# A graph attention layer on one core: a reordered first stage, and two jobs of the second stage swapped between VectorE and ScalarE

## The chip, the cores and the metric

The kernel runs on one core of one Trainium2 chip. The metric is the device time of one execution in microseconds (us), lower is better. PE is TensorE, DVE is VectorE, ACT is ScalarE, POOL is GpSimd, SP is SyncE.

## The reference: what is computed

There are 50,000 nodes with 128 features and 50,000 edges, sorted by destination in the input; the layer groups them by source.

```python
h = maximum(layernorm(x), 0.0)
q = (h[src] @ qW), k = (h[dst] @ kW), v = (h[dst] @ vW)      # 4 heads of 32
att = exp(clip(sum(q * k over a head), -10, 10))
att = att / (segment_sum(att, src)[src] + 1e-08)
out = x + segment_sum(att * v, src)
```

## The kernel before, in words

**First stage** (the `sort_...` functions). It goes over 49 groups `g` of 1,024 edges and, in the same steps, of 1,024 nodes. For the edges, DVE builds one-hots of the bucket of each edge (`hot`, tile `e_hot`), POOL multiplies them by a unit (`e_unit`, L550), PE counts edges per bucket with eight matmuls into `p_rank` (`complete` and `count`, L707), DVE reads the count (`count`, L594), makes ranks (`rank`) and with them two tiles `e_one` and `e_put` (`put`, L608 and L613), and PE places the edges into a table (`place`, L728). For the nodes, DVE takes statistics (L637), POOL turns them into a variance (`moments`), ACT takes `Ln` and `Exp` of it (`n_ln`, `n_rstd`), POOL makes a bias (`shift`, L574), and ACT writes eight normalised tiles (`norm`, L672). PE transposes them in two halves of four (`turn`, L739, all into the one bank `p_hT`), ACT copies each half out with a Relu (its own `turn`, L656), PE multiplies each half by the query weights (`project`, L751, both halves into the one bank `p_q`), ACT copies the first half of the result out (its `keep`, L661) and DVE the second (its `keep`, L620). SP loads `n_x` two groups ahead, and stores `n_h` and `n_q`.

The order in each engine is written out by hand and semaphores join them. What matters of it: PE in step g does `place(g-1)`, `turn(g-2, 0)`, `complete(g)` and `count(g+1)`, `project(g-2, 0)`, `turn(g-2, 1)`, `project(g-2, 1)`. The first `project` of a group needs DVE's `keep` of the group before it, the second needs ACT's `keep`. DVE in step g does `count(g)`, `keep(g-3)`, `rank(g)`, `hot(g+2)`, the statistics of g, `put(g)`. ACT begins step g with `Ln` and `Exp` for g-1.

**Between the stages** DVE squeezes the table into slots with `max` and `match_replace`; the first of four fields is squeezed before the second stage starts, half of the second field (`squeeze_early`) at its start, and the rest in between its steps (L892 to L896, in steps 8 to 167 of 256).

**Second stage** (the `attend_...` functions). It goes over 256 pairs `k` of buckets, each with up to 98 source nodes and 128 slots for edges. POOL issues two indirect DMAs per pair, which gather the rows `h[dst]` into `a_h` (L870); it may run up to eight pairs ahead, since ACT writes the indices `a_idx` eight pairs ahead. `a_hot` is the one-hot of the place of each edge in its bucket: ACT makes it in three instructions, `Abs(place - iota)` twice into `a_off` (L992) and `Relu(1 - a_off)` (L996), four pairs ahead. PE sums pair k-1 into `p_sum` (L1025), spreads the queries of pair k+2 (L1035), transposes `a_h` and `a_hot` of pair k+3 (L1043, L1046) and makes keys and values of pair k+2 (L1052). The trace gives `p_sum` the name of its bank, p_q. DVE in step k does:

```python
a_prod = keys * a_qe                  # L916, one input in PSUM
a_out  = a_mean + a_x                 # L924, pair k-2, both inputs in SBUF
a_att  = reduce(a_prod)               # L927
a_den  = p_sum denominators + 1e-8    # L932, waits for PE's sum of pair k-1
a_clip = clip(a_att)                  # L935
a_inv  = 1 / a_den                    # L938
a_mean = p_sum * a_inv                # L940
a_res  = values * exp(a_clip)         # L946; the exp is ACT's, L974
```

Of the kernel before, what the change touches and what calls it, by code (L numbers as in the profile page):

```python
# [32 lines left out]
ALU = mybir.AluOpType  # L33
# [9 lines left out]
EG = 8  # L43
# [4 lines left out]
def gnn_kernel(nc, x, src, dst, qW, kW, vW, out):  # L48
# [52 lines left out]
    with ExitStack() as ctx:  # L101
# [59 lines left out]
        t_most = sb("t_most", [128, 1])  # L161
        t_full = sb("t_full", [128, 1])
        t_bad = sb("t_bad", [128, 1])
        one_col = sb("one_col", [128, 1])
        over_i = sb("over_i", [1, 1], I32)

        n_x = sb("n_x", [128, GB, EG, D])
# [19 lines left out]
        a_q = sb("a_q", [BUCKET, DEEP, 2, D])  # L187
        a_x = sb("a_x", [BUCKET, DEEP, 2, D])
        a_hot = sb("a_hot", [SLOTS, DEEP, 2, BUCKET])
        a_off = sb("a_off", [SLOTS, 2, 2, BUCKET])  # L190
        a_T = sb("a_T", [128, 2, 4, 128])
        a_qe = sb("a_qe", [SLOTS, 2, 2, D])
        a_prod = sb("a_prod", [SLOTS, 2, 2, D])
        a_att = sb("a_att", [SLOTS, 2, 2, HEADS])
        a_clip = sb("a_clip", [SLOTS, 2, 2, HEADS])
        a_res = sb("a_res", [SLOTS, 2, 2, W])
        a_den = sb("a_den", [BUCKET, 2, 2, HEADS])
        a_inv = sb("a_inv", [BUCKET, 2, 2, HEADS])
        a_mean = sb("a_mean", [BUCKET, 2, 2, D])
        a_out = sb("a_out", [BUCKET, DEEP, 2, D])  # L200
# [106 lines left out]
        sa_exp = sem("sa_exp")  # L307
        sa_res = sem("sa_res")
        sa_sum = sem("sa_sum")
        sa_off = sem("sa_off")  # L310
        sa_den = sem("sa_den")
        sa_inv = sem("sa_inv")
        sa_mean = sem("sa_mean")
        sa_out = sem("sa_out")
# [270 lines left out]
        def sort_vector(dve):  # L585
            def hot(g):
                need(dve, se_placed, g - GB + 1)
                dve.tensor_tensor(e_hot[:, g % GB], rows_b[:], columns_of(col_b[:, EG * g:EG * g + EG], 128),  # L588
                                  ALU.is_equal).then_inc(se_hot, 1)

            def count(g):
                dve.wait_ge(se_counted, g + 1)
                need(dve, se_seen, g)
                dve.tensor_reduce(e_count[:, g % GB, :].rearrange("p (q t) -> p q t", t=2),  # L594
                                  p_rank[:].rearrange("p (q c t) -> p q t c", t=2, q=PAIRS), AX_X,
                                  ALU.max).then_inc(se_seen, 1)

            def rank(g):
                dve.wait_ge(se_seen, g + 1)
                dve.tensor_tensor(e_rank[:, g % GB, :], e_count[:, g % GB, :], mask_i[:, EG * g:EG * g + EG],  # L600
                                  ALU.bitwise_and).then_inc(se_rank, 1)
                dve.wait_ge(se_rank, g + 1)
                dve.tensor_copy(e_row[:, g % GB, :], e_rank[:, g % GB, :]).then_inc(se_row, 1)

            def put(g):
                b, at, width = g % GB, slice(EG * g, EG * g + EG), FIELDS * CAP
                dve.wait_ge(se_row, g + 1)
                dve.tensor_tensor(e_one[:], ranks_b[:], columns_of(e_row[:, b], width),  # L608
                                  ALU.is_equal).then_inc(se_one, 1)
                need(dve, se_placed, g - GB + 1)  # L610
                dve.wait_ge(se_one, g + 1)
                for x in range(2):
                    dve.tensor_tensor(e_put[:, b, :, x], e_one[:], columns_of(piece_h[:, x, at], width),  # L613
                                      ALU.mult).then_inc(se_put, 1)

            def keep(g):
                b, parts = g % GB, parts_of(g)
                dve.wait_ge(sn_q, 2 * g + 2)
                need(dve, sn_qout[b], 16 * (g // GB))
                dve.tensor_copy(n_q[0:parts, b, 4:EG, :], p_q[0:parts, :].rearrange("p (r d) -> p r d", d=D)  # L620
                                ).then_inc(sn_qv, 1)

            def step(g):
                b, ranked = g % GB, g < NG
                if ranked:
                    count(g)
                if dense(g - 3):
                    keep(g - 3)
                if ranked:
                    rank(g)  # L630
                    if g + 2 < NG:
                        hot(g + 2)
                if dense(g):
                    parts = parts_of(g)
                    dve.wait_ge(sn_x[b], 16 * (g // GB) + 16)
                    for j in range(EG):
                        last = dve.bn_stats(n_stats[0:parts, b, j, :], n_x[0:parts, b, j, :])  # L637
                    last.then_inc(sn_stats, 1)
                if ranked:
                    put(g)  # L640

            for q in range(len(SPANS) - 1):
                for g in range(SPANS[q], SPANS[q + 1]):
                    step(g)
                    if q and g == SPANS[q] + 1:
                        table_vector(dve, q - 1)
        def sort_scalar(act):
            def step(g):
# [18 lines left out]
                    act.activation(n_q[0:parts2, b2, 4:EG, :],  # L667
                                   p_q[0:parts2, :].rearrange("p (r d) -> p r d", d=D), ACT.Copy).then_inc(sn_qv, 1)

                def norm(half):  # L670
                    for j in range(4 * half, 4 * half + 4):
                        act.activation(n_h[0:parts1, b1, j, :], n_x[0:parts1, b1, j, :], ACT.Identity,  # L672
                                       bias=n_bias[0:parts1, b1, j:j + 1],
                                       scale=n_rstd[0:parts1, b1, j:j + 1]).then_inc(sn_h, 1)

                if dense(g1):
                    act.wait_ge(sn_var, 2 * g1 + 2)
                    act.activation(n_ln[0:parts1, b1, :], n_var[0:parts1, b1, :], ACT.Ln, scale=1.0 / D,
                                   bias=eps_col[0:parts1, :]).then_inc(sn_ln, 1)
                    act.wait_ge(sn_ln, g1 + 1)  # L680
                    act.activation(n_rstd[0:parts1, b1, :], n_ln[0:parts1, b1, :], ACT.Exp,
                                   scale=-0.5).then_inc(sn_rstd, 1)
                if dense(g2):
                    turn(0)
                if dense(g1):
                    need(act, sn_hout[b1], 16 * (g1 // GB))
                    act.wait_ge(sn_bias, g1 + 1)
                    norm(0)
                if dense(g2):
                    turn(1)  # L690
                    keep()
                if dense(g1):
                    norm(1)
                if dense(g2) and g2 + 3 >= NG:
                    keep_last()

            for g in range(1, ND + 3):
                step(g)
                if g in SPANS[1:-1] or g + 1 == SPANS[-1]:
                    table_scalar(act, span_of(g) - (g in SPANS))  # L700
# [3 lines left out]
        def sort_tensor(pe):  # L704
# [50 lines left out]
            def step(g):  # L755
                if 0 <= g - 1 < NG:
                    place(g - 1)
                if dense(g - 2):
                    turn(g - 2, 0)
                if g < NG:  # L760
                    pe.wait_ge(se_seen, g + 1)
                    if g + 1 not in SPANS:
# [1 line left out]
                if g + 1 < NG:  # L764
                    pe.wait_ge(se_unit, g + 2)
                    count(g + 1, g + 1 in SPANS)
                if dense(g - 2):
                    project(g - 2, 0)
                    turn(g - 2, 1)
                    project(g - 2, 1)  # L770

            pe.wait_ge(se_unit, 1)
# [102 lines left out]
        def attend_vector(dve):  # L875
# [31 lines left out]
            def step(m, b):  # L907
# [17 lines left out]
                if now:  # L925
# [1 line left out]
                    dve.tensor_reduce(a_att[:, c].rearrange("p j h -> p (j h)"),  # L927
                                      a_prod[:, c].rearrange("p j (h d) -> p (j h) d", h=HEADS),
                                      AX_X, ALU.add).then_inc(sa_att, 1)
                if before_:  # L930
                    dve.wait_ge(sa_sum, kp + 1)
                    dve.tensor_scalar(a_den[:, cp], p_prev[:, :, D:W], NORM_EPS, None, ALU.add).then_inc(sa_den, 1)  # L932
                if now:
                    dve.wait_ge(sa_att, k + 1)
                    dve.tensor_scalar(a_clip[:, c], a_att[:, c], -CLIP, CLIP, ALU.max, ALU.min).then_inc(sa_clip, 1)  # L935
                if before_:
                    dve.wait_ge(sa_den, kp + 1)
                    dve.reciprocal(a_inv[:, cp], a_den[:, cp]).then_inc(sa_inv, 1)  # L938
                    dve.wait_ge(sa_inv, kp + 1)
                    dve.tensor_tensor(a_mean[:, cp].rearrange("p j (h d) -> p j h d", h=HEADS),  # L940
                                      p_prev[:, :, 0:D].rearrange("p j (h d) -> p j h d", h=HEADS),
# [9 lines left out]

            columns(0)
            squeeze_early()
            for k in range(DEEP):
                step(0, k)
            for f, (lo, hi) in enumerate(zip(SQUEEZE, SQUEEZE[1:]), 1):
                with dve.Fori(lo, hi) as m:
                    for b in range(DEEP):
# [9 lines left out]
        def attend_scalar(act):  # L968
            def step(m, b):
                k = DEEP * m + b  # L970
                if there(k, NP):
                    need(act, sa_sum, k - 1)
                    act.wait_ge(sa_clip, k + 1)
# [8 lines left out]
                if there(kh, NP):  # L982
# [2 lines left out]

                    act.activation(a_T[:, bh % 2].rearrange("p a b -> p (a b)"), p_aT[bh % 2][:],  # L986
                                   ACT.Relu).then_inc(sa_Tc, 1)
                mh, bh, kh = later(m, b, 4, DEEP)
                if there(kh, NP):
                    need(act, sa_hot, kh - 1)  # L990
                    for j in range(2):
                        act.activation(a_off[:, bh % 2, j, :], iota_f[:], ACT.Abs, scale=-1.0,  # L992
                                       bias=place_col[:, bass.ds(2 * kh + j, 1)]).then_inc(sa_off, 1)
                    need(act, sa_sum, kh - DEEP + 1)
                    act.wait_ge(sa_off, 2 * kh + 2)
                    act.activation(a_hot[:, bh].rearrange("p a b -> p (a b)"),  # L996
                                   a_off[:, bh % 2].rearrange("p a b -> p (a b)"), ACT.Relu, scale=-1.0,
                                   bias=one_col[:]).then_inc(sa_hot, 1)
                mi, bi, ki = later(m, b, AHEAD, DEEP)
                if there(ki, NP):  # L1000
                    need(act, sa_T, ki - DEEP + 1)
# [3 lines left out]
                act.wait_ge(s_dst, f + 1)  # L1005
                act.wait_ge(s_placed, f + 1)
            filled(0)
            attend(act, step, first=-AHEAD, pauses=[(f * LOOPS // FIELDS - 1, filled) for f in range(1, FIELDS)])

        def attend_tensor(pe):  # L1010
            def slots_of(f):
# [100 lines left out]
        def _(dve):  # L1112
# [9 lines left out]
            dve.memset(zero_q[:], 0.0).then_inc(s_zero, 1)  # L1122
            dve.memset(zero_h[:], 0.0).then_inc(s_zero, 1)
            dve.memset(eps_col[:], LN_EPS).then_inc(s_zero, 1)
            dve.memset(one_col[:], 1.0).then_inc(s_zero, 1)
            dve.wait_ge(s_masks, 4)
            dve.tensor_copy(upto[:], upto_f[:]).then_inc(s_upto, 1)
            dve.wait_ge(s_iota, 2)
# [92 lines left out]
```

## Time and profile before

| | |
|---|---|
| median of 3 runs | 1014.67 us (1014.26 to 1017.09) |
| the profiled execution: its time, its span | 1013.79 us, 1012.1 us |
| busy share of the span: PE, DVE, ACT, POOL | 85%, 90%, 80%, 68% |
| first stage, handover, second stage, by the trace | to about 320 us, to 349 us, to the end |
| share of the 16 DMA engines' time in the first and second stage | about 0.75 and 0.64 |

The busy shares are means over two stages that work differently, so each stage is read by itself. Matmuls are pipelined and their ends are modelled, so a PE that is busy is not at its peak.

### The profile page before, as it was taken

To read this page: it belongs to the slowest core of one execution; us is meant where nothing else is said; L and a number is where in the kernel's file an instruction comes from. 1 tells how busy PE (TensorE), PEld (TensorE's weight loads), DVE (VectorE), ACT (ScalarE), POOL (GpSimd) and SP (SyncE) were. 2 spreads that over 40 slices of the span, in tenths; PEclk is the share of its full clock that TensorE was granted. 3 is DMA by queue.
4 is the path that set the end of the run, shared out by engine and by line. 5 is a ranking of instruction groups with operands and counts; after the bars stand their busy time and mean duration, and the time that the engine had idled before them with its cause. 6 is when DMAs were issued, how large, how long until landed. Compare 5 with 4: busy or idle time off the path is not lost.

```text
span 1012.1 us, 26844 instructions
## 1 busy us (share of the span) xinstructions
PE 863.0 (85%) x6033; PEld 734.5 (73%) x6056; DVE 913.0 (90%) x3125; ACT 807.6 (80%) x2447; POOL 686.8 (68%) x967
## 2 busy tenths in 40 slices
PE   3788788888887299999999999999999899999996
PEld 1566666666665288887888887888888788888885
DVE  8999999999997879999999999999999898888887
ACT  2788888888888288888888887888888898888884
POOL 4666666666663177777777777777777777777773
PEclk9999999999999589999999999999999999999998
DMA  3677777777774256665666666666666666666663
GB/s 110 202 252 259 257 244 254 249 261 251 248 251 185 77 152 172 170 172 166 174 168 177 166 171 161 174 169 177 167 172 169 175 172 174 174 171 171 172 176 93
DMA packets 199431, 188.66 MB, mean 186 GB/s; under 512 B 21529, under 2 KB 172433, under 8 KB 199375
## 3 DMA queue, kind: packets, MB, share of 16 engines
q1 hardware_dynamic: 182991, 154.43, 49.1%
q0 software_dynamic: 16384, 33.59, 13.6%
q8 instruction: 23, 0.38, 0.1%
q14 instruction: 33, 0.27, 0.1%
HBM read 111.04 MB, written 76.89 MB: 186 GB/s over the span
## 4 chain that ended last, share of the span: by engine, by line
issue 32%; PE 27%; POOL 21%; DVE 9%; DMA 5%; ACT 5%; POOLq 0%; ACTq 0%; DVEq 0%
POOL a_h L870 20%; PE p_q L751 9%; PE p_rank L707 8%; DMA a_h<-h_rows,a_idx 5%; PE p_hT L739 4%; ACT n_q L661 3%; PE p_tab L728 2%; DVE t_left L803 1%; DVE t_slots L801 1%; PE p_q L1025 1%; PE p_rank L1052 1%; ACT a_off L992 1%; PE p_tab L1043 1%; DVE a_out L924 1%; DVE a_att L927 1%
## 5 line engine op out<-in xcount | busy, mean ns | idle before, releaser
L870 POOL DMA_INDIRECT a_h<-h_rows,a_idx x512 | 492.1, 961 | 180.9 <-issue 149.0
L986 ACT ACTIVATE a_T<-p_tab 128x512 f32<-128x512 f32 x256 | 152.8, 597 | 64.5 <-PE p_tab L1046 56.5
L1025 PE MATMUL p_q<-a_res,a_hot 128*98 128x132 f32 x1024 | 159.1, 278 | 7.8 <-DVE a_res L946 5.6
L1025 PEld LDWEIGHTS p_q<-a_res,a_hot 128*98 128x98 f32 x1024 | 139.8, 165 | 34.9 <-DVE a_mean L940 9.4
L751 PE MATMUL p_q<-q_w,n_hT 128*128 128x128 f32 (+1 forms) x784 | 110.5, 285 | 63.5 <-ACT n_q L661 57.5
L992 ACT ACTIVATE a_off<-iota_f,place_col 128x98 f32<-128x98 f32 x512 | 161.9, 367 | 0.0
L672 ACT ACTIVATE n_h<-n_x,n_bias,n_rstd 128x128 f32<-128x128 f32 (+1 forms) x392 | 160.5, 485 | 0.3 <-POOL n_bias L574 0.3
L751 PEld LDWEIGHTS p_q<-q_w,n_hT 128*128 128x128 f32 (+1 forms) x784 | 100.0, 193 | 82.8 <-ACT n_q L661 69.2
L1035 PE MATMUL p_hT<-a_q,a_T 98*128 98x128 f32 x1024 | 157.2, 276 | 0.7 <-ACT a_T L986 0.7
L1043 PE MATMUL p_tab<-ident,a_h 128*128 128x128 f32 x512 | 104.7, 286 | 47.0 <-DMA a_h<-h_rows,a_idx 41.8
L1035 PEld LDWEIGHTS p_hT<-a_q,a_T 98*128 98x128 f32 x1024 | 136.1, 192 | 1.6 <-ACT a_T L986 1.1
L1052 PE MATMUL p_rank<-kv_w,a_T 128*128 128x256 f32 x512 | 132.6, 382 | 0.0
L1052 PE MATMUL p_tab<-kv_w,a_T 128*128 128x256 f32 x512 | 131.7, 380 | 0.0
L996 ACT ACTIVATE a_hot<-a_off,one_col 128x196 f32<-128x196 f32 x256 | 117.2, 458 | 8.8
L550 POOL TENSOR_TENSOR e_unit<-e_hot,unit_b 128x1024 bf16<-128x1024 bf16 x49 | 93.4, 1907 | 42.1 <-DVE e_hot L588 35.4
L940 DVE TENSOR_TENSOR a_mean<-p_q,a_inv 98x256 f32<-98x256 f32 x256 | 108.7, 424 | 9.1
L1043 PEld LDWEIGHTS p_tab<-ident,a_h 128*128 128x128 f32 x512 | 55.8, 142 | 74.7 <-issue 60.9
L924 DVE TENSOR_TENSOR a_out<-a_mean,a_x 98x256 f32<-98x256 f32 x256 | 106.5, 416 | 0.1
L927 DVE TENSOR_REDUCE a_att<-a_prod 128x8 f32<-128x256 f32 x256 | 105.4, 412 | 0.1
L656 ACT ACTIVATE n_hT<-p_hT 128x512 f32<-128x512 f32 (+1 forms) x98 | 58.3, 595 | 53.5 <-PE p_hT L739 53.2
L1046 PE MATMUL p_tab<-ident,a_hot 128*98 128x128 f32 x512 | 98.8, 275 | 0.1
L979 ACT ACTIVATE a_qe<-p_hT 128x256 f32<-128x256 f32 x256 | 96.4, 376 | 1.5 <-PE p_hT L1035 1.0
(121 smaller groups left out, 1572.3 us busy)
## 6 DMA issues: line engine op xcount, KB each, us to landing
a_q<-q_rows SPq DMA_DIRECT2D x256, 98.0 KB
a_x<-in_x SPq DMA_DIRECT2D x255, 98.0 KB
out<-a_out SPq DMA_DIRECT2D x255, 98.0 KB
n_x<-in_x SPq DMA_DIRECT2D x48, 512.0 KB, 4.1
h_rows<-n_h SPq DMA_DIRECT2D x48, 512.0 KB, 4.9
q_rows<-n_q SPq DMA_DIRECT2D x48, 512.0 KB, 5.6
a_h<-h_rows,a_idx POOLq DMA_INDIRECT x512
n_x<-in_x SPq DMA_DIRECT2D x1, 424.0 KB
```

Source lines behind the costliest of these rows:

```text
L672: act.activation(n_h[0:parts1, b1, j, :], n_x[0:parts1, b1, j, :], ACT.Identity, bias=n_bias[0:parts1, b1, j:j + 1], scale=n_rstd[0:parts1 ...
L751: last = pe.matmul(p_q[0:parts, i * D:(i + 1) * D], n_hT[:, s, i * parts:(i + 1) * parts], q_w[:], start=True, stop=True)
L870: pool.indirect_dma_start(a_h[:, b, j, :], None, h_dram, bass.IndirectOffsetOnAxis(ap=a_idx[:, b, j:j + 1], axis=0)).then_inc(sa_h[b], 16)
L924: dve.tensor_tensor(a_out[:, bo], a_mean[:, c], a_x[:, bo], ALU.add).then_inc(sa_out, 1)
L927: dve.tensor_reduce(a_att[:, c].rearrange("p j h -> p (j h)"), a_prod[:, c].rearrange("p j (h d) -> p (j h) d", h=HEADS), AX_X, ALU.add).t ...
L986: act.activation(a_T[:, bh % 2].rearrange("p a b -> p (a b)"), p_aT[bh % 2][:], ACT.Relu).then_inc(sa_Tc, 1)
L992: act.activation(a_off[:, bh % 2, j, :], iota_f[:], ACT.Abs, scale=-1.0, bias=place_col[:, bass.ds(2 * kh + j, 1)]).then_inc(sa_off, 1)
L996: act.activation(a_hot[:, bh].rearrange("p a b -> p (a b)"), a_off[:, bh % 2].rearrange("p a b -> p (a b)"), ACT.Relu, scale=-1.0, bias=on ...
L1025: last = pe.matmul(p_sum[0:BUCKET, j * W:(j + 1) * W], a_hot[:, bp, j, :], a_res[:, c, j, :], start=True, stop=True)
L1035: last = pe.matmul(p_qe[:, j * D:(j + 1) * D], a_T[0:BUCKET, c, 2 + j, :], a_q[:, bq, j, :], start=True, stop=True)
L1043: pe.transpose(p_aT[bh % 2][:, j * 128:(j + 1) * 128], a_h[:, bh, j, :], ident[:])
L1052: last = pe.matmul(p_kv[bq % 4][:, j * 2 * D:(j + 1) * 2 * D], a_T[:, bq % 2, j, :], kv_w[:], start=True, stop=True)
```

## The change

In the first stage PE's two transposes of a group are moved: the first half is transposed one step earlier, between the two projections of the group before, and the second half goes ahead of the first projection. DVE's `keep(g-3)` goes behind the statistics. ACT computes `Ln` and `Exp` for group g and not g-1, in the middle of its step and behind its `keep`. In the second stage DVE makes `a_hot` in one comparison of two broadcast operands, four pairs ahead, and ACT inverts the denominators as exp(-ln(sum + 1e-8)), ahead of its `Exp` for the pair.

```diff
@@ first stage, DVE
                 if ranked:
                     count(g)
-                if dense(g - 3):
-                    keep(g - 3)
-                if ranked:
                     rank(g)
                     if g + 2 < NG:
                         hot(g + 2)
@@
                         last = dve.bn_stats(n_stats[0:parts, b, j, :], n_x[0:parts, b, j, :])
                     last.then_inc(sn_stats, 1)
+                if dense(g - 3):
+                    keep(g - 3)
                 if ranked:
                     put(g)
@@ first stage, ACT
-                if dense(g1):
-                    act.wait_ge(sn_var, 2 * g1 + 2)
...
                 if dense(g2):
                     turn(0)
                 if dense(g1):
-                    norm(0)
+                    norm(0, 4)
                 if dense(g2):
                     turn(1)
                     keep()
+                if dense(g):
+                    act.wait_ge(sn_var, 2 * g + 2)
...
                 if dense(g1):
-                    norm(1)
+                    norm(4, EG)
@@ first stage, PE
                 if 0 <= g - 1 < NG:
                     place(g - 1)
-                if dense(g - 2):
-                    turn(g - 2, 0)
...
                     count(g + 1, g + 1 in SPANS)
                 if dense(g - 2):
+                    turn(g - 2, 1)
                     project(g - 2, 0)
-                    turn(g - 2, 1)
+                if dense(g - 1):
+                    turn(g - 1, 0)
+                if dense(g - 2):
                     project(g - 2, 1)
@@ second stage, DVE
-                if before_:
-                    dve.wait_ge(sa_sum, kp + 1)
-                    dve.tensor_scalar(a_den[:, cp], p_prev[:, :, D:W], NORM_EPS, None, ALU.add).then_inc(sa_den, 1)
                 if now:
                     dve.wait_ge(sa_att, k + 1)
                     dve.tensor_scalar(a_clip[:, c], a_att[:, c], -CLIP, CLIP, ALU.max, ALU.min).then_inc(sa_clip, 1)
+                mh, bh, kh = later(m, b, 4, DEEP)
+                if there(kh, NP):
+                    need(dve, sa_sum, kh - DEEP + 1)
+                    dve.tensor_tensor(a_hot[:, bh], iota_f[:].unsqueeze(1).to_broadcast([SLOTS, 2, BUCKET]),
+                                      place_col[:, bass.ds(2 * kh, 2)].unsqueeze(2).to_broadcast([SLOTS, 2, BUCKET]),
+                                      ALU.is_equal).then_inc(sa_hot, 1)
                 if before_:
-                    dve.wait_ge(sa_den, kp + 1)
-                    dve.reciprocal(a_inv[:, cp], a_den[:, cp]).then_inc(sa_inv, 1)
                     dve.wait_ge(sa_inv, kp + 1)
@@
-            for k in range(DEEP):
-                step(0, k)
+            for k in range(-4, DEEP):
+                step(k // DEEP, k % DEEP)
@@ second stage, ACT
+                mp, bp, kp = later(m, b, -1, DEEP)
+                if there(kp, NP):
+                    act.wait_ge(sa_sum, kp + 1)
+                    act.activation(a_ln[:, bp % 2], p_sum[0:BUCKET, 0:2 * W].rearrange("p (j w) -> p j w", j=2)[:, :, D:W],
+                                   ACT.Ln, bias=least_col[:]).then_inc(sa_ln, 1)
+                    act.wait_ge(sa_ln, kp + 1)
+                    act.activation(a_inv[:, bp % 2], a_ln[:, bp % 2], ACT.Exp, scale=-1.0).then_inc(sa_inv, 1)
@@
-                    for j in range(2):
-                        act.activation(a_off[:, bh % 2, j, :], iota_f[:], ACT.Abs, scale=-1.0,
-                                       bias=place_col[:, bass.ds(2 * kh + j, 1)]).then_inc(sa_off, 1)
-                    need(act, sa_sum, kh - DEEP + 1)
-                    act.wait_ge(sa_off, 2 * kh + 2)
-                    act.activation(a_hot[:, bh].rearrange("p a b -> p (a b)"),
-                                   a_off[:, bh % 2].rearrange("p a b -> p (a b)"), ACT.Relu, scale=-1.0,
-                                   bias=one_col[:]).then_inc(sa_hot, 1)
```

ACT's loop of the second stage also runs one step longer, for the last pair's denominators.

## Rows read from the trace of the kernel before

**Rows 1.** Busy time by stretch: window, length, engines with instruction counts, clock, DMA, GB/s.
```profile
120.00:180.00 60.00, 49.18 (x383) 38.59 (x389) 54.98 (x155) 49.47 (x127) 36.03 (x85) 1.00 0.72 243
...
800.00:950.00 150.00, 140.55 (x959) 125.16 (x958) 129.09 (x480) 128.13 (x420) 113.44 (x120) 1.00 0.62 173
```

**Rows 2.** The chain of waits from 60 to 300 us: shares, one of its longest pieces.
```profile
by line: PE p_q L751 32.6%; PE p_rank L707 26.8%; PE p_hT L739 14.1%; ACT n_q L661 9.5%; issue 8.9%; PE p_tab L728 7.3%; ACT n_hT L656 0.4%; PE p_tab L725 0.4%; ACTq L489 0.0%
...
185.35 1.73 PE p_rank L707 x8
```

**Rows 3.** Timeline, one group of the first stage: start us, length us, idle before.
```profile
182.85 1.21 DVE L594 TENSOR_REDUCE e_count<-p_rank 128x8 int32<-128x1024 f32 x1
...
184.48 0.69 DVE L620 COPY n_q<-p_q 128x512 f32<-128x512 f32 x1 [0.42 <-PE p_q L751]
184.66 0.29 ACT L678 ACTIVATE n_ln<-n_var,eps_col 128x8 f32<-128x8 f32 x1
...
184.98 0.21 ACT L681 ACTIVATE n_rstd<-n_ln 128x8 f32<-128x8 f32 x1
...
185.41 0.68 DVE L588 TENSOR_TENSOR e_hot<-rows_b,col_b 128x1024 bf16<-128x1024 bf16 x1
...
186.01 1.63 DVE L637 BATCH_NORM_STATS2 n_stats<-n_x 128x6 f32<-128x128 f32 x8
186.17 1.89 POOL L550 TENSOR_TENSOR e_unit<-e_hot,unit_b 128x1024 bf16<-128x1024 bf16 x1 [0.69 <-DVE e_hot L588]
...
187.57 0.78 DVE L608 TENSOR_TENSOR e_one<-ranks_b,e_row 128x512 bf16<-128x512 bf16 x1
...
188.94 0.59 ACT L661 ACTIVATE n_q<-p_q 128x512 f32<-128x512 f32 x1
189.14 1.21 DVE L594 TENSOR_REDUCE e_count<-p_rank 128x8 int32<-128x1024 f32 x1
...
189.58 0.97 PEld L751 LDWEIGHTS p_q<-q_w,n_hT 128*128 128x128 f32 x8 [1.41 <-ACT n_q L661]
...
190.46 0.56 PEld L728 LDWEIGHTS p_tab<-e_put,e_hot 128*128 128x128 bf16 x8
```

**Rows 4.** Line 608 in the whole run: duration ns min/median/max.
```profile
L608 DVE TENSOR_TENSOR e_one<-ranks_b,e_row x49: 400/777/784, 20.0 to 318.8; 128x512 bf16<-128x512 bf16 x49
```

**Rows 5.** Timeline of the first groups, which have no keep yet.
```profile
20.02 0.78 DVE L608 TENSOR_TENSOR e_one<-ranks_b,e_row 128x512 bf16<-128x512 bf16 x1
...
25.30 0.78 DVE L608 TENSOR_TENSOR e_one<-ranks_b,e_row 128x512 bf16<-128x512 bf16 x1
```

**Rows 6.** Gathers of 380 to 795 us, then of 800 to 1000 us, grouped by line.
```profile
L870 POOL DMA_INDIRECT a_h<-h_rows,a_idx x327 | 316.2, 967 | 99.7 <-issue 93.9 <-ACT a_idx L1002 5.8
...
L870 POOL DMA_INDIRECT a_h<-h_rows,a_idx x157 | 149.1, 949 | 47.9 <-issue 47.3 <-ACT a_idx L1002 0.6
```

**Rows 7.** Timeline of the second stage, DVE and POOL, one step without waits.
```profile
617.22 0.41 DVE L924 TENSOR_TENSOR a_out<-a_mean,a_x 98x256 f32<-98x256 f32 x1
617.26 1.19 POOL L870 DMA_INDIRECT a_h<-h_rows,a_idx  x1 [0.30 <-issue]
617.55 0.41 DVE L927 TENSOR_REDUCE a_att<-a_prod 128x8 f32<-128x256 f32 x1
617.88 0.16 DVE L932 TENSOR_SCALAR a_den<-p_q 98x8 f32<-98x8 f32 x1
618.00 0.17 DVE L935 TENSOR_SCALAR a_clip<-a_att 128x8 f32<-128x8 f32 x1
618.08 0.20 DVE L938 RECIPROCAL a_inv<-a_den 98x8 f32<-98x8 f32 x1
618.31 0.42 DVE L940 TENSOR_TENSOR a_mean<-p_q,a_inv 98x256 f32<-98x256 f32 x1
...
618.76 0.94 POOL L870 DMA_INDIRECT a_h<-h_rows,a_idx  x1 [0.30 <-issue]
```

**Rows 8.** Timeline of the handover: the last instruction of the early squeeze.
```profile
357.05 0.54 DVE L904 MATCH_REPLACE8 t_all<-t_slots,t_all 128x384 f32<-128x384 f32 x1
```

More of the change, by code:

```diff
@@ L163, in gnn_kernel @@
         t_bad = sb("t_bad", [128, 1])
-        one_col = sb("one_col", [128, 1])
         over_i = sb("over_i", [1, 1], I32)
@@ L189, in gnn_kernel @@
         a_hot = sb("a_hot", [SLOTS, DEEP, 2, BUCKET])
-        a_off = sb("a_off", [SLOTS, 2, 2, BUCKET])
+        a_ln = sb("a_ln", [BUCKET, 2, 2, HEADS])
         a_T = sb("a_T", [128, 2, 4, 128])
@@ L196, in gnn_kernel @@
         a_res = sb("a_res", [SLOTS, 2, 2, W])
-        a_den = sb("a_den", [BUCKET, 2, 2, HEADS])
+        least_col = sb("least_col", [BUCKET, 1])
         a_inv = sb("a_inv", [BUCKET, 2, 2, HEADS])
@@ L309, in gnn_kernel @@
         sa_sum = sem("sa_sum")
-        sa_off = sem("sa_off")
-        sa_den = sem("sa_den")
+        sa_ln = sem("sa_ln")
         sa_inv = sem("sa_inv")
@@ L668, in keep_last, with norm @@
                                    p_q[0:parts2, :].rearrange("p (r d) -> p r d", d=D), ACT.Copy).then_inc(sn_qv, 1)
-                def norm(half):
-                    for j in range(4 * half, 4 * half + 4):
+                def norm(lo, hi):
+                    for j in range(lo, hi):
                         act.activation(n_h[0:parts1, b1, j, :], n_x[0:parts1, b1, j, :], ACT.Identity,
@@ L674, in norm @@
                                        scale=n_rstd[0:parts1, b1, j:j + 1]).then_inc(sn_h, 1)
-                if dense(g1):
-                    act.wait_ge(sn_var, 2 * g1 + 2)
[L678 to L682, printed above, removed]
                 if dense(g2):
@@ L691, in step @@
                     keep()
+                if dense(g):
+                    b, parts = g % GB, parts_of(g)
+                    act.wait_ge(sn_var, 2 * g + 2)
+                    act.activation(n_ln[0:parts, b, :], n_var[0:parts, b, :], ACT.Ln, scale=1.0 / D,
+                                   bias=eps_col[0:parts, :]).then_inc(sn_ln, 1)
+                    act.wait_ge(sn_ln, g + 1)
+                    act.activation(n_rstd[0:parts, b, :], n_ln[0:parts, b, :], ACT.Exp,
+                                   scale=-0.5).then_inc(sn_rstd, 1)
                 if dense(g1):
-                    norm(1)
+                    norm(4, EG)
                 if dense(g2) and g2 + 3 >= NG:
                     keep_last()
-            for g in range(1, ND + 3):
+            for g in range(ND + 3):
                 step(g)
@@ L987, in step @@
                                    ACT.Relu).then_inc(sa_Tc, 1)
-                mh, bh, kh = later(m, b, 4, DEEP)
-                if there(kh, NP):
-                    need(act, sa_hot, kh - 1)
-                    for j in range(2):
-                        act.activation(a_off[:, bh % 2, j, :], iota_f[:], ACT.Abs, scale=-1.0,
-                                       bias=place_col[:, bass.ds(2 * kh + j, 1)]).then_inc(sa_off, 1)
-                    need(act, sa_sum, kh - DEEP + 1)
-                    act.wait_ge(sa_off, 2 * kh + 2)
-                    act.activation(a_hot[:, bh].rearrange("p a b -> p (a b)"),
-                                   a_off[:, bh % 2].rearrange("p a b -> p (a b)"), ACT.Relu, scale=-1.0,
-                                   bias=one_col[:]).then_inc(sa_hot, 1)
                 mi, bi, ki = later(m, b, AHEAD, DEEP)
@@ L1007, in attend_scalar @@
             filled(0)
-            attend(act, step, first=-AHEAD, pauses=[(f * LOOPS // FIELDS - 1, filled) for f in range(1, FIELDS)])
+            attend(act, step, first=-AHEAD, last=NP + 1, pauses=[(f * LOOPS // FIELDS - 1, filled) for f in range(1, FIELDS)])
         def attend_tensor(pe):
@@ L1124, in _ @@
             dve.memset(eps_col[:], LN_EPS).then_inc(s_zero, 1)
-            dve.memset(one_col[:], 1.0).then_inc(s_zero, 1)
+            dve.memset(least_col[:], NORM_EPS).then_inc(s_zero, 1)
             dve.wait_ge(s_masks, 4)
```

## The prediction, made before the changed kernel ran

> **What bounds the kernel now.** I read the busy times by stretch first, because the two stages have different limits. In the first stage no engine is full: DVE, the busiest, works 55.0 of 60 us [rows 1]. So the limit there is a circle of waits. The chain of waits shows which: nearly all of it is PE, with one foreign member, ACT's copy of the first projected half, at 9.5% [rows 2]. The timeline of one group gives the circle its lengths. It repeats every 6.29 us (182.85 to 189.14). PE runs out of work once in it: its second projection stands idle for 1.41 us until ACT's copy of 0.59 us has ended, and DVE's `keep`, which follows that projection, stands idle for 0.42 us [rows 3]. DVE lies beside this chain and is nearly full, so both matter.
>
> One more thing stands in the same rows. `e_one` starts at 187.57 and takes 0.78 us, while POOL's `e_unit` runs from 186.17 to 188.06; `e_one` ends at 188.35, that is 0.29 us after POOL is done. Its shortest instance takes 0.40, the median 0.777 [rows 4]. So POOL's multiply holds up this DVE instruction, which has two inputs in SBUF, by some 0.37 us per group.
>
> The second stage is bound by POOL. From 380 to 795 us a gather takes 967 ns and there is 0.30 us of issue between gathers; from 800 us on it is 949 ns [rows 6]. POOL waits for nobody. A free gather takes 0.94 and repeats every 1.25 us, which makes 2.50 us per pair; 512 of them are 640 us. PE works 140.6 and DVE 129.1 of 150 us there [rows 1], so both have a little left, and making either faster gives nothing.
>
> **First stage, DVE.** With `keep` behind the statistics, the second half of `p_q` has long been projected when DVE comes to it, and the wait of 0.42 us goes. The copy itself (0.69) stays. It now lies between `hot` and `put`, in which time POOL's `e_unit` ends. From the start of `hot` (185.41) the statistics come 0.60 later and `put` another 1.56 (186.01 to 187.57); with the copy, `e_one` starts at 0.60 + 1.56 + 0.6 = 2.8 after `hot`, while `e_unit` ends at 188.06 - 185.41 = 2.65 after it. So `e_one` should run in 0.40 to 0.45. The cycle can be made up in another way too: the first groups have no `keep` at all and repeat in 25.30 - 20.02 = 5.28 us with `e_one` held up [rows 5]. Adding 0.69 and taking 0.37 off gives 5.60 us.
>
> **First stage, PE and ACT.** Can PE follow? Its new circle is eight counting matmuls (1.73 [rows 2]), a transposing half (p_hT has 14.1% of the chain, 0.89 us of each 6.29 for two halves, so 0.45 [rows 2]), a projection (0.97), the other half, a projection, and placing (0.56 [rows 3]): 5.1 us of work. It still waits for ACT's copy between the projections: that copy starts about 0.2 after the first projection's weights are loaded, takes 0.59, and 0.45 of this is covered by the transposes. This makes 5.1 + 0.35 = 5.45 us. What leaves the circle is ACT's second `turn` copy, which stood between the projections. The first projection now needs DVE's later `keep`, which ends 1.3 + 0.3 + 0.6 + 1.56 + 0.69 = 4.45 after DVE's count starts. PE's next counting then starts some 3.3 us behind this and ends about 4 us after the next DVE count has started, 1.6 us before DVE asks for it. `Ln` and `Exp` (0.29 and 0.21) move behind ACT's copy; the variance is ready about 6.2 us after DVE's count (statistics, `e_unit`, then 1.9 of small POOL instructions), nearly when ACT comes to it. ACT's own work is 49.5 of 60 us, or 5.2 per group [rows 1]. SP queues each load of `n_x` behind the store of `n_q`, which waits for the later `keep`; but the load waits for normalised tiles that come later still, and leads its use by two groups. DMA time of 0.72 at 6.29 becomes 0.81 at 5.6, below full.
>
> All this holds by tenths of a microsecond. I take 5.6 us for each of the 46 groups with a `keep`: 46 x 0.69 = 32 us gained. The ends are 15 us (if `e_one` stays held up or another wait of 0.35 appears) and 38 us (a circle of 5.45).
>
> **Handover.** The early squeeze on DVE ends at 357.6 [rows 8], and only then do the first four one-hots come, which ACT made before. DVE starts its first pair some 3 us later. POOL has indices for several pairs by then, and the other engines catch up because they need less than 2.5 us per pair. Without that cover it would cost 3 us; I take 0.
>
> **Second stage, the swap.** ACT loses three instructions per pair and gains two of 0.29 and 0.21 (nearest rows, of the first stage). It was not the bound, so this gives nothing. DVE loses `a_den` and `a_inv`. They start 0.12 and 0.23 ahead of their successors (617.88 to 618.00, 618.08 to 618.31), 0.35 together [rows 7]. It gains a comparison of 2 x 98 elements. The nearest row is `a_out`, 256 elements of the same type in 0.41, its successor 0.33 later; 60 elements fewer at 0.96 per ns make 0.35 and 0.27. `a_clip` loses its cover and comes 0.12 later behind `a_att` at the most. So DVE is at 2.1 to 2.2 us per pair as before; with the squeeze's pieces about 2.45, still below 2.50. The detour of the denominators over ACT takes about 0.60 from PE's sum to `a_mean` and not 0.43, but its circle (sum, inverse, mean, `a_res`, next sum) is 2.35. In the last three pairs this latency shows: 0.5 us in all.
>
> **What the comparison does to the gathers.** At 617.22 `a_out`, both inputs in SBUF, starts 0.04 ahead of a gather, and this gather takes 1.19 and not 0.94. The next one, with no such instruction at its start, takes 0.94 again [rows 7]. The gathers' mean of 967 is the average of many at 0.94 and a few such ones; all 512 cost about 8 us over 0.94 now. The new comparison also has both inputs in SBUF. If it starts within 0.30 ahead of a gather it delays it by 0 to 0.30, 0.15 on the mean. Gathers start every 1.25, so 24% of 256 comparisons would be hit by chance: 9 us. The comparison would start 0.55 after `a_att`, and in the stretch after 800 us this often falls just ahead of a gather, so I take 80 hits and 12 us. The bounds are 0 and a lock-in: each hit stretches the pair, which moves the next comparison towards the next gather; that settles near 2.66 us per pair, 0.16 x 256 = 41 us.
>
> The Trainium skill (SBUF — State Buffer, section Who interferes with whom) says that a DVE instruction with two SBUF inputs contends with a GpSimd instruction that reads SBUF; that agrees with `e_one` at 0.78. The same section infers that a `tensor_tensor` does not hold up descriptor generation. By that the comparison would cost the gathers nothing, which is rival one; the row with 1.19 speaks against it.
>
> **Sum.** 1013.8 - 32 + 12 + 0.5 = 994.3 for the profiled execution, which lies 0.9 below the median of the runs: 995 us.
>
> **Rivals.**
> 1. The comparison does not touch the gathers (with operands that repeat a few elements it may read little): 1014.7 - 32 + 0.5 = 983 us. Against it: 1.19 beside `a_out`. Chance 0.16.
> 2. The first stage settles near 5.95 us, since POOL's small instructions hold up `e_one` in place of `e_unit`, or ACT comes late with the copy between the projections: 15 us gained, 12 given back, 1012 us; with few hits 1005. For it: every margin there is 0.1 to 0.4. Chance 0.14.
> 3. Slower: the comparison locks in on the gathers for the whole second stage, 41 us: 1014.7 - 32 + 41 = 1024 us. It decides from 32 / 256 = 0.125 us per pair on. For it: `a_clip` to gather is a fixed distance while POOL bounds. Against it: gathers land unevenly and the phase moves, and after 800 us the mean is only 949. Chance 0.10.
>
> **How the numbers follow.** The forecast (991 to 1003) has 0.60. The range runs from rival one, with room for a circle of 5.5, to the lower half of rival two: 979 to 1008. Out of it are rival three and parts of two. A measurement of this kernel tells 0.3%, 3 us, from no change. Faster: the forecast, rival one and most of two, 0.85. Same: 0.05. Slower: 0.10.
>
> **What the profile after would show.** The count's distance in the first stage: 5.6 (5.95: rival two). `e_one` median 0.40 to 0.45. No wait ahead of DVE's `keep`, and about 0.4 and not 1.4 us ahead of the second projection. Last gather's start earlier by 20 us. Mean gather 985 to 995 ns (967 or less: rival one; over 1010: rival three). The gather still without waits, and DVE below PE's share. The prediction is wrong if a wait for `a_inv`, or for `a_hot` on PE, stands in the second stage with more than 5 us.

## The result and the profile after

The changed kernel takes 980.68 us (median of 4 runs, 980.04 to 982.01) against 1014.46 us beside it: a ratio of 0.9668, 95% interval 0.9642 to 0.9693, 34 us less. That lies at the lower edge of the range (979 to 1008), 14 us under the predicted 995, and near the rival of 983.

The page of the profiled execution begins so:

```profile
span 979.1 us, 25927 instructions
...
PE 864.4 (88%) x6056; PEld 719.2 (73%) x6056; DVE 915.1 (93%) x2869; ACT 652.5 (67%) x2191; POOL 687.1 (70%) x967
```

ACT went from 80% to 67%. The time is not where ACT's relief is, though. Busy time by stretch, one stretch of the first stage, then two of the second, with and without the squeeze (columns as in [rows 1]):

```profile
120.00:180.00 60.00, 56.59 (x440) 43.63 (x440) 58.20 (x176) 54.88 (x142) 43.22 (x98) 1.00 0.82 286
...
345.00:760.00 415.00, 379.60 (x2607) 324.53 (x2606) 400.65 (x1310) 251.66 (x978) 315.06 (x328) 1.00 0.64 170
765.00:965.00 200.00, 190.68 (x1311) 168.92 (x1312) 184.48 (x577) 126.84 (x488) 150.53 (x159) 1.00 0.65 176
```

In the first stage DVE now works 58.2 of 60 us, PE 56.6, and DMA stands at 0.82. The chain of waits from 60 to 270 us answers to [rows 2]:

```profile
by line: DVE n_stats L632 20.0%; DVE e_count L592 14.8%; PE p_q L749 11.7%; PE p_rank L705 9.0%; DVE e_hot L586 8.8%; DVE n_q L618 7.6%; DVE e_put L611 6.5%; issue 5.4%; DVE e_one L606 4.2%; ACT n_q L658 3.5%; PE p_tab L726 2.4%; PE p_hT L7
```

It was PE and is now mostly DVE. That window is a mixture, though: the chain runs along DVE up to 207 us and from there along PE with ACT's copy, as the chain of 210 to 270 us shows:

```profile
by line: PE p_q L749 38.9%; PE p_rank L705 31.7%; ACT n_q L658 11.1%; PE p_tab L726 8.5%; PE p_hT L737 8.0%; issue 1.9%; ACTq L657 0.3%
```

The groups are 5.48 us apart in both parts. Where PE with ACT's copy closed the circle alone, it and DVE are now level, and no run separates which of them sets the 5.48. One group in the timeline, against [rows 3]:

```profile
180.81 1.21 DVE L592 TENSOR_REDUCE e_count<-p_rank 128x8 int32<-128x1024 f32 x1
...
182.34 0.68 DVE L586 TENSOR_TENSOR e_hot<-rows_b,col_b 128x1024 bf16<-128x1024 bf16 x1
...
182.94 1.64 DVE L632 BATCH_NORM_STATS2 n_stats<-n_x 128x6 f32<-128x128 f32 x8
...
183.10 1.89 POOL L548 TENSOR_TENSOR e_unit<-e_hot,unit_b 128x1024 bf16<-128x1024 bf16 x1 [0.79 <-DVE e_hot L586]
...
184.49 0.68 DVE L618 COPY n_q<-p_q 128x512 f32<-128x512 f32 x1
...
185.08 0.42 DVE L606 TENSOR_TENSOR e_one<-ranks_b,e_row 128x512 bf16<-128x512 bf16 x1
...
186.29 1.21 DVE L592 TENSOR_REDUCE e_count<-p_rank 128x8 int32<-128x1024 f32 x1
...
186.47 0.60 ACT L658 ACTIVATE n_q<-p_q 128x512 f32<-128x512 f32 x1 [0.40 <-PE p_q L749]
...
187.12 0.97 PEld L749 LDWEIGHTS p_q<-q_w,n_hT 128*128 128x128 f32 x8 [0.55 <-ACT n_q L658]
```

The count repeats after 186.29 - 180.81 = 5.48 us and not 6.29. DVE's copy has no wait; `e_unit` ends at 184.99, before `e_one` starts at 185.08, and `e_one` takes 0.42; the weights of the second projection wait 0.55 us and not 1.41. Over the run, `e_one` answers to [rows 4]:

```profile
L606 DVE TENSOR_TENSOR e_one<-ranks_b,e_row x49: 409/415/784, 20.0 to 285.0; 128x512 bf16<-128x512 bf16 x49
```

Its last instance starts at 285.0 and not 318.8: 33.8 us gained. 1.4 us of it are given back in the handover, where DVE waits 4.49 us for the last table and not 3.10. PE's order around the last placing is the old one, but the projections ahead of it now wait for DVE's later copy, so that PE places 2.85 us after `e_put` has ended and not 1.5:

```profile
285.17 1.68 PEld L749 LDWEIGHTS p_q<-q_w,n_hT 128*128 128x128 f32 x8 [1.30 <-DVE n_q L618]
...
289.17 0.56 PEld L726 LDWEIGHTS p_tab<-e_put,e_hot 128*128 128x128 bf16 x8
...
290.80 0.88 DVE L785 SCALAR_TENSOR_TENSOR t_all<-p_tab,t_low 128x128 f32<-128x128 f32 x4 [4.49 <-ACT t_low L779]
```

From the first gather to the last it is 962.7 - 316.7 = 646.1 us; before, 996.0 - 349.1 = 646.9. The 0.8 us between them are no more than traces of one and the same second stage differ (646.3 in experiment 1, 647.7 in experiment 3, both with the old one), so no gain can be told there. 33.8 - 1.4 + 0.8 - 0.2 at the end is the 33.0 us by which the span is shorter. The gathers of 345 to 760 us and of 765 to 965 us, grouped by line, against [rows 6]:

```profile
L869 POOL DMA_INDIRECT a_h<-h_rows,a_idx x328 | 316.0, 963 | 100.2 <-issue 98.1 <-ACT a_idx L998 2.1
...
L869 POOL DMA_INDIRECT a_h<-h_rows,a_idx x159 | 150.8, 949 | 48.5 <-issue 41.1 <-ACT a_idx L998 7.3
```

The means, 963 and 949 ns, are those of before. The 0.30 us ahead of each gather is the same whether it is put down to issue or to `a_idx`. The timeline of DVE and POOL in the second stage, two places:

```profile
396.51 0.42 DVE L915 TENSOR_TENSOR a_prod<-p_tab,a_qe 128x256 f32<-128x256 f32 x1
...
397.62 0.17 DVE L931 TENSOR_SCALAR a_clip<-a_att 128x8 f32<-128x8 f32 x1
397.84 0.36 DVE L935 TENSOR_TENSOR a_hot<-iota_f,place_col 128x196 f32<-128x196 f32 x1
...
398.00 1.02 POOL L869 DMA_INDIRECT a_h<-h_rows,a_idx  x1 [0.30 <-issue]
398.12 0.42 DVE L940 TENSOR_TENSOR a_mean<-p_q,a_inv 98x256 f32<-98x256 f32 x1
...
398.79 0.41 DVE L915 TENSOR_TENSOR a_prod<-p_tab,a_qe 128x256 f32<-128x256 f32 x1
...
811.35 0.42 DVE L935 TENSOR_TENSOR a_hot<-iota_f,place_col 128x196 f32<-128x196 f32 x1
811.38 0.94 POOL L869 DMA_INDIRECT a_h<-h_rows,a_idx  x1 [0.30 <-issue]
```

At 397.84 the comparison starts 0.16 ahead of a gather, and the gather takes 1.02. At 811.35 it starts only 0.03 ahead; now the gather is untouched and the comparison takes 0.42 instead of 0.36. So the two do get in each other's way, for less than I had priced. A free step of DVE is 398.79 - 396.51 = 2.28 us.

### The profile page after: what moved, and what is told of

It is laid out like the page before. It is cut to its first block, busy times and chain, and to the rows that moved or that the text cites. A ratio compares the mean times of both kernels' runs of the same rounds, so it can differ in the third digit from the quotient of the medians.

```text
span 979.1 us, 25927 instructions
## 1 busy us (share of the span) xinstructions
PE 864.4 (88%) x6056; PEld 719.2 (73%) x6056; DVE 915.1 (93%) x2869; ACT 652.5 (67%) x2191; POOL 687.1 (70%) x967
## 4 chain that ended last, share of the span: by engine, by line
DVE 51%; PE 17%; issue 15%; POOL 7%; DMA 4%; ACT 4%; DVEq 2%; ACTq 0%; POOLq 0%
POOL a_h L869 6%; DVE n_stats L632 6%; DVE a_out L923 5%; DVE a_att L926 5%; DVE a_prod L915 4%; DVE e_count L592 4%; DVE a_hot L935 4%; PE p_q L1021 4%; DVE a_res L946 3%; DMA a_h<-h_rows,a_idx 3%; PE p_q L749 3%; DVE t_all L893 2%; DVE e_hot L586 2%; DVE t_top L891 2%; PE p_rank L1048 2%
## 5 line engine op out<-in xcount | busy, mean ns | idle before, releaser
L1021 PE MATMUL p_q<-a_res,a_hot 128*98 128x132 f32 x1024 | 165.6, 284 | 38.9 <-DVE a_res L946 36.9
L1021 PEld LDWEIGHTS p_q<-a_res,a_hot 128*98 128x98 f32 x1024 | 126.7, 164 | 97.5 <-DVE a_mean L940 65.6
L974 ACT ACTIVATE a_ln<-p_q,least_col 98x8 f32<-98x8 f32 x256 | 68.5, 268 | 179.3 <-PE p_q L1021 176.9
L749 PE MATMUL p_q<-q_w,n_hT 128*128 128x128 f32 (+1 forms) x784 | 114.2, 290 | 16.7 <-ACT n_q L658 14.1
L749 PEld LDWEIGHTS p_q<-q_w,n_hT 128*128 128x128 f32 (+1 forms) x784 | 97.5, 195 | 30.7 <-ACT n_q L658 25.6
L1039 PE MATMUL p_tab<-ident,a_h 128*128 128x128 f32 x512 | 100.7, 278 | 17.5 <-DMA a_h<-h_rows,a_idx 16.1
L935 DVE TENSOR_TENSOR a_hot<-iota_f,place_col 128x196 f32<-128x196 f32 x256 | 93.1, 365 | 10.4
L1048 PEld LDWEIGHTS p_rank<-kv_w,a_T 128*128 128x128 f32 x512 | 88.2, 192 | 6.8
L1048 PEld LDWEIGHTS p_tab<-kv_w,a_T 128*128 128x128 f32 x512 | 87.2, 190 | 6.6
```

The costliest lines, as they stand in the source:

```text
L749: last = pe.matmul(p_q[0:parts, i * D:(i + 1) * D], n_hT[:, s, i * parts:(i + 1) * parts], q_w[:], start=True, stop=True)
L935: dve.tensor_tensor(a_hot[:, bh], iota_f[:].unsqueeze(1).to_broadcast([SLOTS, 2, BUCKET]), place_col[:, bass.ds(2 * kh, 2)].unsqueeze(2).t ...
L1021: last = pe.matmul(p_sum[0:BUCKET, j * W:(j + 1) * W], a_hot[:, bp, j, :], a_res[:, c, j, :], start=True, stop=True)
L1039: pe.transpose(p_aT[bh % 2][:, j * 128:(j + 1) * 128], a_h[:, bh, j, :], ident[:])
L1048: last = pe.matmul(p_kv[bq % 4][:, j * 2 * D:(j + 1) * 2 * D], a_T[:, bq % 2, j, :], kv_w[:], start=True, stop=True)
```

## The experiments

All kernels are variants of the two; every time is a median, and each ratio is to the kernel before on the same chip.

**1. The first stage alone** (`sort_vector`, `sort_scalar`, `sort_tensor` of the changed kernel in the kernel before).

> The kernel before with the first stage of the changed one, the second stage as before. My theory: the whole gain is the first stage's (33.4 us between the 4th and the last group, 1.4 given back in the handover), and the second stage is bound by the gathers either way: 980 to 984 us, groups 5.48 us apart. Rival: the second stage's swap gave part of it by fewer or shorter gather delays: 985 to 990.

979.9 us, ratio 0.9670 (0.9654 to 0.9686). The last `e_one` starts at 285.1 us, as in the changed kernel (285.0). The whole gain is here.

**2. The second stage alone** (the reverse).

> The kernel before with the second stage of the changed one alone. My theory now: 1012 to 1016 us, no difference, since gathers have the same mean (959 against 961 ns). The theory of the prediction (the comparison delays gathers by 12 us net): 1026 us. Rival, that the swap helps: 1005 or less.

1014.6 us, ratio 1.0011 (1.0000 to 1.0023): no difference. Its gathers from 380 to 795 us, grouped by line, are as in [rows 6], 961 and not 967 ns:

```profile
L868 POOL DMA_INDIRECT a_h<-h_rows,a_idx x328 | 315.2, 961 | 100.3 <-issue 99.6 <-ACT a_idx L997 0.6
```

The prediction's 12 us are not there, with the old first stage either.

**3. DVE's copy alone moved.**

```diff
@@ sort_vector of the kernel before
-                if dense(g - 3):
-                    keep(g - 3)
...
                     last.then_inc(sn_stats, 1)
+                if dense(g - 3):
+                    keep(g - 3)
```

> Of the first stage DVE's copy alone is moved, PE and ACT keep the old order. Theory A, PE's circle with ACT's two copies between the projections closes at 6.28 us by itself (4.87 of work and 1.41 of waiting): 6.28 us per group, 1012 to 1016 us, DVE only waits elsewhere. Theory B, DVE's wait and the delayed e_one set the pace: 5.6 to 5.9 us per group, 984 to 998 us.

1015.9 us, ratio 1.0022 (1.0012 to 1.0033), groups 6.29 us apart. Its timeline:

```profile
181.47 1.90 POOL L550 TENSOR_TENSOR e_unit<-e_hot,unit_b 128x1024 bf16<-128x1024 bf16 x1
...
182.42 1.22 DVE L608 TENSOR_TENSOR e_one<-ranks_b,e_row 128x512 bf16<-128x512 bf16 x1
...
184.97 0.59 ACT L660 ACTIVATE n_q<-p_q 128x512 f32<-128x512 f32 x1
...
185.62 0.97 PEld L750 LDWEIGHTS p_q<-q_w,n_hT 128*128 128x128 f32 x8 [1.41 <-ACT n_q L660]
```

Line 608 over the run (columns as in [rows 4]):

```profile
L608 DVE TENSOR_TENSOR e_one<-ranks_b,e_row x49: 411/1220/1895, 20.0 to 320.3; 128x512 bf16<-128x512 bf16 x49
```

PE's wait for ACT's copy is untouched: 33 times in 60 to 270 us, 46.6 us in all, in this kernel and in the one before. DVE's spare time moved from the copy into `e_one`, which now takes 1.22 us (182.42 to 183.64) and ends 0.27 us after the multiply of POOL that runs from 181.47 to 183.37. A wait that is taken away beside the chain turns up at the next instruction. The profile's own chain of waits runs through DVE here (`e_one` 14.8% of 60 to 270 us), since an instruction that is held up without a semaphore shows no wait. That PE's circle closes without DVE is read from the unchanged wait, and from experiment 4, in which it is gone.

**4. PE's and ACT's order alone**, DVE's copy left where it was.

> PE's and ACT's new order, DVE's copy left ahead of rank. Theory A: PE's circle falls to 5.4, DVE becomes the bound with e_one still delayed by POOL: 5.28 + 0.61 = 5.9 us per group, 46 x 0.38 = 17 us gained, 995 to 999 us, e_one median still 0.78. Theory B (the order of DVE alone mattered): 1010 us or more. If e_one is not delayed in this order: 5.5, 980.

997.5 us, ratio 0.9849 (0.9831 to 0.9867), groups 5.9 us apart (5.90 mean from the 4th to the last). `e_one` is still delayed:

```profile
L608 DVE TENSOR_TENSOR e_one<-ranks_b,e_row x49: 406/781/785, 20.0 to 303.3; 128x512 bf16<-128x512 bf16 x49
```

PE's wait for ACT's copy of the projection is down from 46.6 us to 0.2 between 60 and 270 us. The bound in its place is not DVE alone, as I had expected: the chain of waits has ACT's `n_h` with 21.5% and POOL's `e_unit` with 15.3%, and PE waits 43.2 us for ACT's `n_hT`. So PE's and ACT's order is worth 16 us by itself, DVE's nothing, and both together 33: what each frees is bounded by the other.

**5. DVE's copy between rank and the one-hot.** It waits for nobody there, but POOL's multiply is not covered.

```diff
@@ sort_vector of the changed kernel
                     rank(g)
+                if dense(g - 3):
+                    keep(g - 3)
+                if ranked:
                     if g + 2 < NG:
                         hot(g + 2)
```

> The changed kernel with DVE's copy between rank and the one-hot, so still without a wait for PE, but no longer covering POOL's multiply. My theory, the cover counts: e_one is delayed again (0.78), 5.28 + 0.61 = 5.89 us per group, 46 x 0.4 = 19 us slower than the changed kernel, 997 to 1001 us. Rival, only the wait counted: 5.48 us per group, 980 us.

997.9 us, ratio 0.9842 (0.9826 to 0.9858). Timeline, DVE and POOL:

```profile
182.97 0.68 DVE L586 TENSOR_TENSOR e_hot<-rows_b,col_b 128x1024 bf16<-128x1024 bf16 x1
183.73 1.89 POOL L548 TENSOR_TENSOR e_unit<-e_hot,unit_b 128x1024 bf16<-128x1024 bf16 x1 [1.22 <-DVE e_hot L586]
185.12 0.78 DVE L606 TENSOR_TENSOR e_one<-ranks_b,e_row 128x512 bf16<-128x512 bf16 x1
```

`e_unit` ends at 185.62, `e_one` at 185.90, 0.28 later, as before the change. The copy hardly waits in either kernel (2.1 us in all 46 groups here, 0 in the changed one), and DVE's groups grow from 5.48 to 5.87 us, by about the 0.36 by which `e_one` is longer. So the place of the copy is worth 17 us by what it covers, and the rival is out.

**6. The comparison directly ahead of a_out**: the block of `a_hot` moved from behind `a_clip` to behind `a_prod`, otherwise the changed kernel.

> The changed kernel with the comparison directly ahead of a_out, so two instructions with two SBUF inputs each in a row, 0.68 us. Theory 1, a gather waits only for the one instruction that runs when it starts: delays of at most 0.3 us each, 4 to 12 us in all (7.2 in the changed kernel), 977 to 986 us. Theory 2, it is held through both: delays up to 0.55 us, 15 to 25 us in all, 988 to 1000 us.

978.5 us, ratio 0.9652 (0.9636 to 0.9668); the interval overlaps that of the changed kernel, so no difference can be told. Timeline:

```profile
779.05 0.35 DVE L921 TENSOR_TENSOR a_hot<-iota_f,place_col 128x196 f32<-128x196 f32 x1
779.09 1.14 POOL L869 DMA_INDIRECT a_h<-h_rows,a_idx  x1 [0.30 <-issue]
779.33 0.42 DVE L929 TENSOR_TENSOR a_out<-a_mean,a_x 98x256 f32<-98x256 f32 x1
```

The gather is 0.20 longer: until the comparison's end (779.40) less 0.11, not until that of `a_out` (779.75). In this trace seven gathers start during a comparison and ahead of its `a_out`. One starts only 0.025 us after the comparison and is not held. The other six are 0.00 to 0.19 us longer, each to within 0.01 us the comparison's end less the gather's start less 0.13. Theory 1 holds: a gather waits for the instruction that runs at its start, and comes in ahead of the next.

**7. The comparison as two instructions with one tensor input each.**

```diff
-                    dve.tensor_tensor(a_hot[:, bh], iota_f..., place_col..., ALU.is_equal).then_inc(sa_hot, 1)
+                    for j in range(2):
+                        last = dve.tensor_scalar(a_hot[:, bh, j, :], iota_f[:], place_col[:, bass.ds(2 * kh + j, 1)], None,
+                                                 ALU.is_equal)
+                    last.then_inc(sa_hot, 1)
```

> The changed kernel with the comparison as two tensor_scalar instructions of 98 elements against a column of places, one tensor input in SBUF each. My theory, two tensor inputs in SBUF are what delays a gather: no gather is longer beside a_hot, a_out's 5 to 8 us stay, 975 to 981 us. Rival, this form is held up itself until the gather ends, as a_clip sometimes is (0.32 for 0.16): a_hot 0.5 us or more at times, DVE becomes the bound, 990 us or more.

995.6 us, ratio 0.9819 (0.9803 to 0.9836): 15 us slower than the changed kernel, a miss of mine in time. On the gathers I was right: of the 54 that start during an `a_hot`, none is over 0.05 us longer. But the form is dearer. Its line over the run:

```profile
L936 DVE TENSOR_SCALAR a_hot<-iota_f,place_col x512: 253/272/518, 324.4 to 978.4; 128x98 f32<-128x98 f32 x171
```

The gathers from 380 to 760 us, grouped by line:

```profile
L869 POOL DMA_INDIRECT a_h<-h_rows,a_idx x289 | 275.4, 953 | 105.7 <-issue 77.9 <-ACT a_idx L999 27.9
```

Two of 0.272, for one of 0.364. The mean gather is shorter (953), but POOL's idle time ahead of a gather rose from 0.305 to 105.7 / 289 = 0.366 us. POOL began to wait, since ACT and PE, which free the index ring, run at DVE's pace.

The rival's mechanism is in the trace too: of the 512 instructions 144 take 0.31 us or more, up to 0.52, and 141 of these end 0.03 to 0.09 us after a gather does. One such place, where the gather ends at 500.50, the two comparisons at 500.54:

```profile
499.56 0.94 POOL L869 DMA_INDIRECT a_h<-h_rows,a_idx  x1 [0.30 <-issue]
...
500.00 0.54 DVE L936 TENSOR_SCALAR a_hot<-iota_f,place_col 128x98 f32<-128x98 f32 x2
```

But it is the smaller part of the price. Over the pairs with squeeze, `a_mean` starts 0.378 us after the first comparison on the mean and not 0.280, which is 16 us in 159 pairs. The median is 0.368, so 14 of the 16 us are the form and some 2 the holding.

**8. The comparison on DVE with the denominators left there too.**

```diff
@@ attend_scalar: no Ln and Exp of the sum; attend_vector
+                    dve.tensor_scalar(a_ln[:, cp], p_prev[:, :, D:W], NORM_EPS, None, ALU.add).then_inc(sa_ln, 1)
...
+                    dve.reciprocal(a_inv[:, cp], a_ln[:, cp]).then_inc(sa_inv, 1)
```

> The changed kernel with the comparison on DVE, but a_den and the reciprocal also left there; ACT makes neither. My theory: DVE needs 2.09 + 0.27 + 0.26 = 2.62 us per pair over the 160 pairs with squeeze and 2.36 after; 160 x 0.12 = 19 us slower, 996 to 1004 us, with POOL waiting for indices there. Rival, DVE has room enough: 978 to 984 us.

991.6 us, ratio 0.978 (0.976 to 0.9799): 11 us slower than the changed kernel, between my 19 and the rival's 0. The timeline:

```profile
565.87 0.41 DVE L926 TENSOR_REDUCE a_att<-a_prod 128x8 f32<-128x256 f32 x1
...
568.22 0.41 DVE L926 TENSOR_REDUCE a_att<-a_prod 128x8 f32<-128x256 f32 x1
568.43 0.94 POOL L869 DMA_INDIRECT a_h<-h_rows,a_idx  x1 [0.64 <-issue]
```

A step is 2.35 us and not 2.28. 0.07 over the 160 pairs with squeeze is 11 us. POOL sits idle 0.64 ahead of this gather, though the profile calls it issue. In this trace 29 gathers have over 0.33 us ahead of them, 12 us more than the usual 0.305 in all; in the changed kernel there are 2, with 0.3 us. So in that stretch DVE is no longer below the bound but level with it.

## Why the prediction was right or wrong, point by point

- **The first stage's bound, a circle of PE with ACT's two copies, DVE beside it and nearly full: right.** Experiments 3 and 4 show the circle together, and 4 that ACT and POOL stand behind it beside DVE.
- **DVE's copy as a cover for POOL's multiply: right**, and shown by itself in 5. The Trainium skill (SBUF — State Buffer, section Who interferes with whom) has two SBUF inputs on DVE contend with a GpSimd instruction that reads SBUF; the 0.78 and 0.42 of `e_one` agree.
- **The size of the first stage: too small.** I took 5.60 us per group and it is 5.48, so 37 and not 32 us by the repeating group; with the steps around the tables the trace gives 33.8. PE's new circle, estimated at 5.45 us, closes at 5.48 by the chain of 210 to 270 us. The term that was off is DVE's cycle: I added the copy's full 0.69 to the first groups' 5.28, but the next instruction starts 0.59 after it (184.49 to 185.08). The other 0.02 are not accounted for.
- **Handover: 0 taken, 1.4 lost**, by a wait that I had not looked at: the last placing comes behind projections that now wait for DVE's later copy. The later one-hots, which I did look at, cost POOL nothing.
- **Second stage bound by the gathers, the swap worth nothing by itself: right** (experiment 2). ACT's busy time fell by 155 us (807.6 to 652.5), which bought no time.
- **The 12 us that the comparison would add to the gathers: wrong; this is the failed step.** The mechanism exists (397.84, 811.35, experiment 6, and its absence in 7). I priced 80 hits at 0.15. Counted over the trace of the changed kernel, 51 gathers start during a comparison; 21 are over 0.05 us longer, and together all are 2.3 us longer. The window is narrower than I said: the delay is the end of the DVE instruction less the gather's start, less some 0.127, so 0.24 and not 0.30 for an instruction of 0.364, and a comparison that starts under 0.04 ahead gives way itself. And the hits repeat at one distance, 0.16 to 0.21 us, where each costs only 0.03 to 0.08. `a_out`'s own delays fell meanwhile from 8.0 to 5.1 us (as many gathers, later in the instruction), which cancels the comparison's. I had held these fixed. The forecast of 994.3 for the profiled execution was 13.5 us too high: 12 by this term, 1.8 by the first stage, 0.8 between the first gather and the last and 0.3 of the 0.5 for the last pairs, less the 1.4 of the handover. That 981 lies in the stated range at all is due to the range reaching down to rival one, not to the sum. Why the engines settle at that distance was not tried.
- **Lock-in (rival 3): its fixed distance appeared, its price did not.** Rival 1 came nearest in time for another reason than it gave: not that the comparison leaves gathers alone, but that hits are few, short and offset.
- **The detour of the denominators: no cost taken beyond 0.5 us, and a sign of being wrong appeared.** I had said that the prediction is wrong if a wait for `a_inv` stands with more than 5 us. It does, by the waits of 360 to 980 us (us in total, times, longest):

```profile
DVE a_mean L940 <- ACT a_inv L977: 11.9, 27, 1.5
```

All 27 waits come after 820 us, behind the squeeze, where DVE works 184.5 of 200 us and has room. The gathers show none of it (949 ns there, as before), and experiment 1, without the detour, takes no less time. So the sign was badly chosen: a wait of an engine that is below the bound cost nothing here.

- **DVE per pair: 2.1 to 2.2 taken, 2.28 measured.** `a_clip` to `a_hot` is 0.22 us and not 0.10. In the stretch with the squeeze that puts DVE level with POOL: the chain of waits of 345 to 760 us is made of DVE's lines (a_out 11.2%, a_att 11.1%, a_prod 10.1%), where before it was 28.0% gathers and 40.5% issue in the same stretch. DVE's share is 93% against PE's 88%, and I had said that it would be below. I called this margin safe; 7 and 8 show that 0.07 more per pair costs 11 us.

## What to carry to other kernels

When the chain of waits is closed by one engine and a second one is nearly full beside it, changing the order of one alone gives nothing or half (0 and 16 us here against 33 together); look for both before moving either. An instruction that another engine's work does not lengthen is worth placing where that engine is busy: the copy out of PSUM takes 0.68 beside POOL's multiply and 0.69 elsewhere, and was worth 17 us by its place alone. A chance collision between two periodic engines is priced badly by a mean; say what distance they settle at, or carry its bounds and leave it out of the sum.

## What the runs showed of the hardware that I had not expected

- The start of a POOL gather waits for a running DVE `tensor_tensor` with both inputs in SBUF: 0.94 becomes 1.02 to 1.19. With one input in PSUM it does not: in the kernel before, 59 gathers start during `a_prod` alone, and none takes over 0.95. With one tensor input and a scalar column (experiment 7) no gather was over 0.05 us longer. If the DVE instruction starts only 0.02 to 0.03 us ahead of the gather, the gather keeps its 0.94 and the DVE instruction is the one that grows (0.36 to 0.42).
- That form with one tensor input and a scalar column is held up by the gather instead. Of the first of each two comparisons of experiment 7, 54 start 0.46 to 0.70 us after a gather has started; 53 of them take 0.31 us or more and not 0.27. Of the 114 that start earlier beside a gather, none does.
- An index that is computed in the loop costs DVE its own time ahead of the instruction. The line of the comparison has a register operation of 69 ns ahead of 240 of its 256 instances. In these 240, `a_clip` to `a_hot` is 0.218 us at the median; where none stands in between it is as little as 0.08. So up to 0.14 of the 0.22 is the index:

```profile
L935 DVE TENSOR_TENSOR a_hot<-iota_f,place_col x256: 348/364/429, 325.2 to 963.0; 128x196 f32<-128x196 f32 x128
L935 DVEq FUSED_REGOPS  x240: 65/69/81, 351.6 to 952.8; - x120
```

- A `tensor_scalar` of 98 elements against a scalar column took 0.253 at the least, so two of them take longer than one `tensor_tensor` of 196 (0.364).
